# Keys projected in odd turns, queries and values in even ones, and the expert matrices read and split during the drain of phase one

## The chip, the cores and the metric

One Trainium2 chip; the program uses one of its cores. The metric is device time in microseconds of one execution; three runs of the kernel before are given. One further execution was recorded by the profiler, and all rows come from it. The engines are TensorE (PE; its weight loads are PEld), VectorE (DVE), ScalarE (ACT), GpSimd (POOL) and SyncE (SP, which here only issues DMA transfers). Each runs its own instructions in order and waits on semaphores for the others.

## The reference

One transformer layer over 64 graphs of 128 nodes with 512 features: attention with an adjacency bias inside each graph, then a mixture of 8 experts with the two best per token.

```
x: (64, 128, 512)   adj: (64, 128, 128)   Wq, Wk, Wv, Wo: (512, 512)   expert_W: (8, 512, 512)
q, k, v = heads(layernorm(x) @ W.T)                       # 16 heads of 32
a = q @ k.T * 512**-0.5 + (adj + adj)
a = where(any(a != 0, -1), a, -inf);  p = softmax(a), nan -> 0
x = x + (p @ v) @ Wo.T
s = max(layernorm(x) @ gate_W + gate_b, 1e-4);  p = softmax(s);  top 2 of 8
w = max(p, 0.1), divided by the sum over the two chosen
x = x + sum over the two chosen e of w_e * (layernorm(x) @ expert_W[e] + expert_b[e]) / 2
```

## The kernel before

All products that need float32 accuracy on TensorE are made from two parts: an operand is split into a rounded high part (ScalarE copies it into the rounding type) and a low part (VectorE or GpSimd subtracts the high part from the original), and three products, high x high, high x low and low x high, are summed (`three`, lines 401 to 404).

**Phase one** (`phase_a`) is attention, the second layer norm and the routing. It is written out as turns t from -6 to 71, each of four quarters c; every engine walks the same turns and has its own work for (t, c). In turn t graph t has its scores (line 473), bias, maximum and exponentials; graph t-1 has its probabilities transposed (482) and, in the kernel before, half of its product with the values (493), the other half falling into turn t+1. Two graphs form a pair p that is normalised and projected together, some turns ahead.

What TensorE projects in a quarter is set by `big(t, c)`: K, K, Q, Q of pair t//2+1 in even turns; O of graph t-3, V, O of graph t-2, V in odd turns. A unit of 512 columns takes one of two PSUM banks (`ps_p[c % 2]`), and the unit two quarters earlier must have been read out of it (`emptied`): K and Q by ScalarE's high part and then VectorE's low part (`low_part`, lines 718 and 720), V by ScalarE, O by VectorE's residual addition (772). `small(t, c)` sets the transposes of x (`X`, odd turns) and of the second norm (`X2`, even turns).

Scores need K and Q stacked over partitions. SyncE writes their high and low parts to a DRAM buffer (`keep_k`, `keep_q`, line 281; the buffer is `kq_parts`) and reads them back in the other arrangement (`stack_k`, `stack_q`, line 289, into `ks` and `qs`, two buffers each by the parity of the graph). A read waits for the write, and for the scores of the graph two before, which used the same buffer (`hold(s_full, ...)`). SyncE's list per turn is written by hand: in an odd turn it ends with stack_k of the next (even) graph, keep_q of its pair, a store of results, and stack_q; even turns start with both stacks of the next graph and end with keep_k.

VectorE's other work in phase one: the scores with bias and their row minima (744), the largest absolute value (748), inverse sums (763, 765), the low part of x (731), statistics of x (754) in odd turns, residual and second statistics (772 to 776) in odd turns, and the routing: `gate_scores` and `choose` (805 to 817) in odd turns, `weigh` and `find_places` in even ones, strings of small operations. GpSimd normalises the probabilities (1000), makes the low part of the attention output (1034), the reciprocal roots (968 and around) and scatters the routed rows into lists in DRAM (1009). The gate product (519) is the last thing TensorE does in an even turn; the first of them belongs to turn 4.

At the end VectorE computes which tile of rows belongs to which expert (928 to 951), and SyncE writes eight padding blocks of zeros behind the lists (391). All engines meet there.

**Phase two** (`phase_b`) reads the eight expert matrices (1100), splits each (1140 on ScalarE, 1162 on VectorE), and then, for 135 tiles of 128 listed rows, gathers (1154), transposes (1115), splits, multiplies with the expert's matrix (1127 to 1129), adds the bias, weights, and adds the rows into the output (1215).

Of the kernel before, what the change touches and what calls it, by code (L numbers as in the profile page):

```python
# [78 lines left out]
def build(nc, x, adj, WqT, WkT, WvT, WoT, gate_W, gate_b, expert_W, expert_b, consts, out):  # L79
# [7 lines left out]
    with top:  # L87
# [20 lines left out]
        zero_tile = sb(top, "zero_tile", [P, W])  # L108
        const_in, ident_in = sem("const_in"), sem("ident_in")
# [6 lines left out]
def phase_a(nc, v):  # L116
# [9 lines left out]
    with mem:  # L126
# [7 lines left out]
        w_hi = {n: sb(f"w{n}_hi", [P, DC, D], f32r) for n in "kqvo"}  # L134
        w_lo = {n: sb(f"w{n}_lo", [P, DC, D], f32r) for n in "kqvo"}
# [8 lines left out]
        xT_hi = sb("xT_hi", [P, 2, DC, 2 * P], f32r)  # L144
        xT_lo = sb("xT_lo", [P, 2, DC, 2 * P], f32r)
        qT_hi, qT_lo = sb("qT_hi", [P, 2, DC, P], f32r), sb("qT_lo", [P, 2, DC, P], f32r)
        kT_hi, kT_lo = sb("kT_hi", [P, 2, DC, P], f32r), sb("kT_lo", [P, 2, DC, P], f32r)
        qs = sb("qs", [3 * HD, 2, HC, DC, P], f32r)
        ks = sb("ks", [3 * HD, 2, HC, DC, P], f32r)
        vv = sb("vv", [P, 4, D])  # L150
        prob = sb("prob", [P, 2, DC, HC, P])
        pT = sb("pT", [P, 2, HC, P])
# [59 lines left out]
        half_done = sem("half_done")  # L212
        pool_held = sem("pool_held")
# [7 lines left out]
        def big(t, c):  # L221

            p = t // 2
            kind, n, part = ([("K", p + 1, 0), ("K", p + 1, 1), ("Q", p + 1, 0), ("Q", p + 1, 1)],
                             [("O", t - 3, 0), ("V", p + 1, 0), ("O", t - 2, 0), ("V", p + 1, 1)])[t % 2][c]
            return (kind, n, part) if (ok(n) if kind == "O" else okp(n)) else None

        def small(t, c):

            if t % 2 and c in (1, 2):  # L230
                return ("X", t // 2 + 2, c - 1) if okp(t // 2 + 2) else None
            if t % 2 == 0 and c % 2 == 0:
                return ("X2", t - 4 + c // 2, 0) if ok(t - 4 + c // 2) else None
            return None
# [29 lines left out]

        RSTD, ROUTE, PLACE = 8, 24, 4
        STACK = 16 * 3

# [4 lines left out]
        def _(sp):  # L272
# [66 lines left out]
            sp.dma_start(const[:, P:C_ALL], v["consts"][:, P:C_ALL]).then_inc(const_in, 16)  # L339
            sp.dma_start(stage("q"), wide["q"]).then_inc(stage_in["q"][0], 16)  # L340
            sp.dma_start(stage("v"), wide["v"]).then_inc(stage_in["v"][0], 16)
            rows_in(2)
            rows_in(3)
# [14 lines left out]
            stack_q(1)  # L358

            for t in range(0, LAST + 1):  # L360
                odd = t % 2
                if not odd and t and ok(t + 1):
                    stack_k(t + 1)
                    stack_q(t + 1)
                if ok(t + 6):
                    rows_in(t + 6)
                if ok(t + 2):
                    adjacency_in(t + 2)
                if odd:
                    if ok(t + 1):  # L370
                        stack_k(t + 1)
                        keep_q((t + 1) // 2)
                    if ok(t - 3):
                        store(t - 3)
                    if ok(t + 1):
                        stack_q(t + 1)
                else:
                    if ok(t - 3):
# [5 lines left out]
                    if ok(t + 2):  # L384
                        keep_k((t + 2) // 2)
# [3 lines left out]
            for e in range(E):  # L389
                end = sp.value_load(ends[0:1, e:e + 1], min_val=0, max_val=ROWS - P)  # L390
                sp.dma_start(x_lists[bass.ds(end, P), :], zero_tile[:, :]).then_inc(padded, 16)
            sp.wait_ge(padded, 16 * E)
            for r in range(2):
# [4 lines left out]
        def _(pe):  # L398
# [86 lines left out]
            def times_v(b, c):  # L485
# [6 lines left out]
                for h in range(HC):  # L492
                    last = mm(ps_o[HD * h:HD * h + HD, P * c:P * c + P], vv[:, b % 4, HD * (HC * c + h):HD * (HC * c + h) + HD],
                              pT[:, c % 2, h, :], start=True, stop=True)
                last.then_inc(pv_done, 1)

            pe.wait_ge(ident_in, 16)

            for t in range(FIRST, LAST + 1):
                for c in range(DC):  # L500
                    if ok(t):
                        scores(t, c)
                    b, half = (t - 1, 0) if c else (t - 2, 2)
                    if c % 2 == 0 and ok(b):
                        times_v(b, half)
                        times_v(b, half + 1)
# [4 lines left out]
                    p = (t - 4) // 2  # L511
                    if c == 3 and t % 2 == 0 and okp(p):
                        pe.wait_ge(xn2T_done, 2 * p + 2)
                        if p == 0:
                            pe.wait_ge(small_in, 32)
                        else:
# [745 lines left out]
```

## Time and profile before

| | us |
|---|---|
| median of 3 runs | 1746.37 (1745.27 to 1746.92) |
| the profiled execution's own time | 1747.44 |
| its span, first to last instruction | 1745.6 |
| TensorE busy | 1612.6 (92%) |
| VectorE busy | 1266.8 (73%) |
| ScalarE, GpSimd busy | 974.5, 950.8 |

A busy share is a mean over the whole span. It hides that the kernel has stages, so the page's slices and the stretches come first, then single stretches in order of time. "Idle before" stands in brackets behind an instruction, with what ended it; "issue" there means that the profile shows no other engine as the cause, which a DMA's arrival can be.

### The profile page before, as it was taken

The page shows a single profiled execution, that of the slowest core. Times are in us where ns is not written, and L with a number is a line of the kernel's source. Part 1 is how long each engine was busy: PE and PEld are TensorE (multiplying, and loading weights), DVE is VectorE, ACT ScalarE, POOL GpSimd, SP SyncE. Part 2 cuts the span into 40 slices and gives each one's busy share as a digit, 9 for nine tenths or more (in the row PEclk, how much of TensorE's full clock was granted, in tenths as well). Part 3 has the DMA queues.
Part 4 walks back from the last instruction along what each step waited for, and adds up shares of the span by engine and source line. Part 5 has one row for each costly group of instructions (what it writes and reads, how often), then busy time and mean ns, then how long its engine had stood idle before and what let it go on. Part 6 is the DMA issues. An engine that isn't in the chain of part 4 may idle for free. (4 is left out here: it accounts for less than half of the span.)

```text
span 1745.6 us, 43276 instructions
## 1 busy us (share of the span) xinstructions
PE 1612.6 (92%) x11856; PEld 1382.4 (79%) x11856; DVE 1266.8 (73%) x4700; ACT 974.5 (56%) x3093; POOL 950.8 (54%) x1691
## 2 busy tenths in 40 slices
PE   5899999999999999999999999997159999999996
PEld 4898888888888888888888888885147888888885
DVE  4568888888888888888788888877564555555554
ACT  3587777777777777777777777776131111111111
POOL 2345655556555565565565555656315565665565
PEclk9899999999999999999999999998579999999998
DMA  7777887788877888867878778783567888898886
GB/s 225 195 199 209 233 234 209 223 228 242 237 213 209 231 245 230 224 194 222 224 226 219 213 199 228 221 225 103 197 232 148 164 167 161 160 173 166 158 164 110
DMA packets 188618, 351.83 MB, mean 202 GB/s; under 512 B 20960, under 2 KB 30304, under 8 KB 188256
## 3 DMA queue, kind: packets, MB, share of 16 engines
q1 hardware_dynamic: 136096, 239.54, 49.3%
q0 software_dynamic: 29680, 69.55, 20.1%
q10 hardware_dynamic: 22608, 39.99, 7.7%
q8 instruction: 102, 1.67, 0.4%
q14 instruction: 132, 1.08, 0.2%
HBM read 189.48 MB, written 159.52 MB: 200 GB/s over the span
## 5 line engine op out<-in xcount | busy, mean ns | idle before, releaser
L609 ACT ACTIVATE prob<-prob,nmax 128x128 f32<-128x128 f32 x1024 | 398.5, 394 | 224.3 <-DVE amax L748 214.5
L1000 POOL TENSOR_TENSOR prob<-prob,rinv 128x512 f32<-128x512 f32 x256 | 261.6, 1042 | 223.4 <-DVE rinv L765 223.3
L1215 POOL DMA_INDIRECT out<-yt,token x135 | 211.1, 1563 | 215.8 <-DVE yt L1184 102.0
L744 DVE CUSTOM_DVE_ANT_0 prob<-ps_s,bias 128x128 f32<-128x128 f32 x1024 | 237.1, 287 | 90.4 <-PE ps_s L473 57.3
L1147 ACT ACTIVATE xgT_hi<-ps_x 128x512 fp32r<-128x512 f32 x135 | 80.6, 598 | 363.4 <-PE ps_x L1115 331.9
L1127 PE MATMUL ps_y<-we_hi,xgT_hi 128*128 x540 | 226.7, 420 | 26.9 <-DVE xgT_lo L1170 22.6
L1129 PE MATMUL ps_y<-we_hi,xgT_lo 128*128 x540 | 214.9, 398 | 0.0
L1128 PE MATMUL ps_y<-we_lo,xgT_hi 128*128 x540 | 214.6, 397 | 0.0
L609 ACT ACTIVATION_READ_ACCUMULATOR prob<-prob,nmax 128x1 f32 x1024 | 195.9, 191 | 0.0
L647 ACT ACTIVATE pT<-ps_t 128x512 f32<-128x512 f32 x256 | 150.0, 586 | 78.9 <-PE ps_t L482 78.9
L748 DVE TENSOR_REDUCE amax<-prob 128x4 f32<-128x512 f32 x256 | 175.6, 686 | 8.9
L1170 DVE TENSOR_TENSOR xgT_lo<-ps_x,xgT_hi 128x512 fp32r<-128x512 f32 x135 | 93.2, 691 | 113.4 <-ACT xgT_hi L1147 108.0
L473 PEld LDWEIGHTS ps_s<-ks,qs 96*128 96x128 f32 x1024 | 141.5, 193 | 42.8 <-issue 36.3
L482 PE MATMUL ps_t<-const,prob 128*128 128x128 f32 x1024 | 167.1, 287 | 3.0 <-POOL prob L1000 1.5
L473 PE MATMUL ps_s<-ks,qs 96*128 96x128 f32 x1024 | 155.0, 274 | 14.8 <-issue 9.2
L1009 POOL DMA_INDIRECT x_lists<-xn,pos x128 | 128.8, 1006 | 64.0 <-DVE pos L869 36.5
L402 PE MATMUL ps_p<-xT_hi,wq_hi 128*128 128x256 f32 x512 | 148.9, 291 | 8.7 <-DVE kT_lo L718 8.6
L402 PE MATMUL ps_p<-xT_hi,wk_hi 128*128 128x256 f32 x512 | 151.8, 297 | 1.4 <-DVE xT_lo L731 1.4
L403 PE MATMUL ps_p<-xT_lo,wk_hi 128*128 128x256 f32 x512 | 146.3, 286 | 0.0
L404 PE MATMUL ps_p<-xT_hi,wk_lo 128*128 128x256 f32 x512 | 146.1, 285 | 0.0
L404 PE MATMUL ps_p<-xT_hi,wq_lo 128*128 128x256 f32 x512 | 143.1, 279 | 0.0
L403 PE MATMUL ps_p<-xT_lo,wq_hi 128*128 128x256 f32 x512 | 143.0, 279 | 0.0
(151 smaller groups left out, 4253.0 us busy)
## 6 DMA issues: line engine op xcount, KB each, us to landing
ks<-kq_parts SPq DMA_DIRECT2D x192, 256.0 KB, 4.9
qs<-kq_parts SPq DMA_DIRECT2D x192, 256.0 KB, 6.1
xg<-x_lists ACTq DMA_DIRECT2D x135, 260.5 KB
xin<-x SPq DMA_DIRECT2D x64, 256.0 KB, 8.0
kq_parts<-kT_hi SPq DMA_DIRECT2D x32, 512.0 KB
kq_parts<-kT_lo SPq DMA_DIRECT2D x32, 512.0 KB
kq_parts<-qT_hi SPq DMA_DIRECT2D x32, 512.0 KB
kq_parts<-qT_lo SPq DMA_DIRECT2D x32, 512.0 KB
```

Source lines behind the costliest of these rows:

```text
L402: mm(out_, lhs_hi, rhs_hi, start=first, stop=False)
L403: mm(out_, lhs_hi, rhs_lo, start=False, stop=False)
L404: return mm(out_, lhs_lo, rhs_hi, start=False, stop=last)
L473: last = mm(ps_s[c % 2][:, P * h:P * h + P], qs[:, r, h, c, :], ks[:, r, h, c, :], start=True, stop=True)
L609: last = nc.scalar.activation(prob[:, r, c, h, :], prob[:, r, c, h, :], ACT.Exp, bias=nmax[:, r, i:i + 1], scale=-1.0, accum_out=rsum[:, r ...
L744: last = nc.vector.tensor_tensor_reduce(out=prob[:, r, c, h, :], in0=ps_s[c % 2][:, P * h:P * h + P], in1=bias[:, b % 4, :], scale=-1.0, s ...
L748: nc.vector.tensor_reduce(amax[:, r, HC * c:HC * c + HC], prob[:, r, c, :, :], axis=AX.X, op=ALU.max, apply_absolute_value=True).then_inc( ...
L1000: tt(prob[:, r, q], prob[:, r, q], rinv[:, r, HC * q:HC * q + HC].unsqueeze(2).to_broadcast([P, HC, P]), ALU.mult)\
L1127: nc.tensor.matmul(ps_y[r][:, :], xgT_hi[:, r, c, :], hi, start=c == 0, stop=False)
L1128: nc.tensor.matmul(ps_y[r][:, :], xgT_hi[:, r, c, :], lo, start=False, stop=False)
L1129: last = nc.tensor.matmul(ps_y[r][:, :], xgT_lo[:, r, c, :], hi, start=False, stop=c == DC - 1)
L1215: pool.indirect_dma_start(out=out, out_offset=bass.IndirectOffsetOnAxis(ap=token[:, m, :], axis=0), in_=yt[:, r, :], in_offset=None, compu ...
```

## The change

- **Projections.** Even turns now project Q, Q, V, V of pair t//2+1; odd turns O, K, O, K, with K of pair t//2+2. Before turn 3, where there is no O, K's units move to neighbouring quarters. x is transposed in even turns (quarters 1 and 3). Statistics of x move to even turns, its normalisation to odd ones, and the reciprocal root to the fourth quarter of even turns.
- **SyncE.** Both stacks of the next graph stand first in every turn; K and Q are both written in even turns. The rows of x are read seven turns ahead instead of six.
- **Values.** All four products with the values stand together at the start of turn t+2; `pT` has four buffers instead of two. The gate product stands right behind the first scores of an odd turn.
- **Expert matrices.** `we` (high and low of each expert) and `e_bias` get memory that phase one also uses for its weights, x parts, stacks and values. From turn 61 on SyncE reads the matrices as these become free: four after the last V, one after the last stores of K and Q, two after the last scores, one after the last O. ScalarE's high parts and VectorE's low parts (two of them GpSimd's) stand at hand-set quarters. Phase two no longer reads or splits them.
- **Pad blocks.** SyncE writes four of the eight, ScalarE the other four.

```diff
-            kind, n, part = ([("K", p + 1, 0), ("K", p + 1, 1), ("Q", p + 1, 0), ("Q", p + 1, 1)],
-                             [("O", t - 3, 0), ("V", p + 1, 0), ("O", t - 2, 0), ("V", p + 1, 1)])[t % 2][c]
+            if t < 3 and t % 2:
+                c = {0: 1, 1: 3}.get(c, 0) if t < 0 else {1: 1, 2: 3}.get(c, 0)
+            kind, n, part = ([("Q", p + 1, 0), ("Q", p + 1, 1), ("V", p + 1, 0), ("V", p + 1, 1)],
+                             [("O", t - 3, 0), ("K", p + 2, 0), ("O", t - 2, 0), ("K", p + 2, 1)])[t % 2][c]
...
-            if t % 2 and c in (1, 2):
-                return ("X", t // 2 + 2, c - 1) if okp(t // 2 + 2) else None
+            if t % 2 == 0 and c % 2:
+                return ("X", t // 2 + 2, c // 2) if okp(t // 2 + 2) else None
...
+        HI_AT = [(B - 2, 1), (B - 2, 2), (B - 1, 1), (B - 1, 2), (B, 2), (B + 1, 0), (B + 1, 2), (B + 2, 3)]
+        LO_AT = {0: (B - 2, 3), 2: (B - 1, 3), 4: (B, 3), 5: (B + 1, 2), 6: (B + 2, 0), 7: (B + 3, 0)}
+        POOL_LO_AT = {1: (B - 2, 3), 3: (B - 1, 3)}
...
             for t in range(0, LAST + 1):
                 odd = t % 2
-                if not odd and t and ok(t + 1):
+                if t and ok(t + 1):
                     stack_k(t + 1)
                     stack_q(t + 1)
-                if ok(t + 6):
-                    rows_in(t + 6)
+                if t == B - 3:
+                    hold(V_full, B)
+                    for e in range(4):
+                        expert_in(e)
+                if t == B - 2:
+                    hold(kd_out, 32 * (B // 2))
+                    hold(qd_out, 32 * (B // 2))
+                    expert_in(4)
+                if t == B:
+                    hold(s_full, DC * B)
+                    expert_in(5)
+                    expert_in(6)
+                if t == B + 2:
+                    hold(O_full, B)
+                    expert_in(7)
+                    hold(pv_done, DC * B)
+                    sp.dma_start(v["e_bias"][:, :], ...).then_inc(ebias_in, 16)
+                if ok(t + 7):
+                    rows_in(t + 7)
                 if ok(t + 2):
                     adjacency_in(t + 2)
                 if odd:
-                    if ok(t + 1):
-                        stack_k(t + 1)
-                        keep_q((t + 1) // 2)
                     if ok(t - 3):
                         store(t - 3)
-                    if ok(t + 1):
-                        stack_q(t + 1)
                 else:
+                    if t and ok(t + 2):
+                        keep_k((t + 2) // 2)
                     if ok(t - 3):
                         store(t - 3)
                     if ok(t - 2):
                         residual_in(t - 2)
                     if ok(t - 1):
                         residual_in(t - 1)
                     if ok(t + 2):
-                        keep_k((t + 2) // 2)
+                        keep_q((t + 2) // 2)
...
-            for e in range(E):
+            for e in range(0, E, 2):
...
-                    b, half = (t - 1, 0) if c else (t - 2, 2)
-                    if c % 2 == 0 and ok(b):
-                        times_v(b, half)
-                        times_v(b, half + 1)
+                    p = (t - 5) // 2
+                    if c == 0 and t % 2 and okp(p):
+                        gate(p)
+                    if c == 0 and ok(t - 2):
+                        for q in range(DC):
+                            times_v(t - 2, q)
...
-                    if t % 2 == 0 and c >= 2 and ok(t + 2 + c):
-                        first_norm(t + 2 + c)
+                    if odd_turn(t) and c >= 2 and ok(t + 3 + c):
+                        first_norm(t + 3 + c)
...
+                    if (t, c) in HI_AT:
+                        e = HI_AT.index((t, c))
+                        act.wait_ge(raw_in[e], 16)
+                        nc.scalar.activation(expert(e, 0), expert(e, 1).bitcast(f32), ACT.Copy).then_inc(we_hi_done, 1)
+            act.wait_ge(fill_done, 1)
+            act.wait_ge(spare_out, 16 * (3 * E - 2))
+            for e in range(1, E, 2):
+                end = act.value_load(ends[0:1, e:e + 1], min_val=0, max_val=ROWS - P)
+                act.dma_start(x_lists[bass.ds(end, P), :], zero_tile[:, :]).then_inc(padded, 16)
...
-                    if odd and c >= 2 and ok(t + 3 + c):
-                        first_stats(t + 3 + c)
+                    if not odd and c >= 2 and ok(t + 4 + c):
+                        first_stats(t + 4 + c)
+                    for e, at in LO_AT.items():
+                        if at == (t, c):
+                            dve.wait_ge(we_hi_done, e + 1)
+                            tt(expert(e, 1), expert(e, 1).bitcast(f32), expert(e, 0).bitcast(f32), ALU.subtract).then_inc(we_lo_done, 1)
...
-                    p = (t + 4) // 2
-                    if c == 1 and not odd and okp(p):
-                        first_rstd(p)
+                    p = (t + 6) // 2
+                    if c == 3 and not odd and okp(p):
+                        first_rstd(p)
+                    for e, at in POOL_LO_AT.items():
+                        if at == (t, c):
+                            hold(we_hi_done, e + 1)
+                            tt(expert(e, 1), expert(e, 1).bitcast(f32), expert(e, 0).bitcast(f32), ALU.subtract).then_inc(we_lo_done, 1)
...
-            for e in range(E):
-                sp.dma_start(we_lo[:, own(e)].bitcast(f32)...).then_inc(raw_in[e], 16)
-            sp.dma_start(e_bias[:, :], ...).then_inc(ebias_in, 16)
...
-                    if g == -1 and j == N - 1:
-                        for e in range(E):
-                            act.wait_ge(raw_in[e], 16)
-                            nc.scalar.activation(we_hi[:, own(e)], we_lo[:, own(e)].bitcast(f32), ACT.Copy).then_inc(we_hi_done, 1)
...
-            for e in range(E):
-                dve.wait_ge(we_hi_done, e + 1)
-                tt(we_lo[:, own(e)], we_lo[:, own(e)].bitcast(f32), we_hi[:, own(e)].bitcast(f32), ALU.subtract).then_inc(experts_in, 1)
```

## Rows read from the trace of the kernel before

**Rows 1.** page, 40 slices: TensorE's granted clock in tenths of full speed
```profile
PEclk9899999999999999999999999998579999999998
```

**Rows 2.** stretches: length, each engine's busy us (instructions), clock, DMA share, GB/s
```profile
45.40:129.44 84.04, 80.09 (x640) 74.07 (x640) 51.05 (x238) 60.02 (x209) 31.63 (x58) 0.92 0.74 196
...
129.44:164.77 35.33, 35.33 (x304) 31.47 (x303) 28.33 (x125) 26.39 (x86) 17.30 (x36) 1.00 0.67 181
...
605.31:642.01 36.70, 35.87 (x304) 31.41 (x303) 30.61 (x136) 26.97 (x92) 21.35 (x40) 1.00 0.82 234
...
129.44:1157.63 1028.19, 1005.65 (x8485) 881.59 (x8484) 853.89 (x3720) 755.40 (x2570) 593.19 (x1109) 1.00 0.79 222
...
1175.30:1202.00 26.70, 22.26 (x183) 17.33 (x183) 22.34 (x114) 20.00 (x75) 16.36 (x26) 0.87 0.42 124
...
1202.00:1253.20 51.20, 20.26 (x129) 13.80 (x129) 32.05 (x127) 12.66 (x29) 24.78 (x45) 0.63 0.36 131
...
1253.20:1286.80 33.60, 2.23 (x8) 1.43 (x8) 19.15 (x10) 16.25 (x10) 2.62 (x6) 0.50 0.97 364
...
1286.80:1727.00 440.20, 435.91 (x2129) 355.65 (x2130) 251.01 (x397) 78.94 (x133) 253.19 (x393) 0.99 0.83 157
```

**Rows 3.** timeline of TensorE: gate product; start us, us; first and last of 29
```profile
129.44 0.64 PE L519 MATMUL ps_g<-xn2T,gate_w 128*32 128x256 f32 x8
...
1157.63 0.64 PE L519 MATMUL ps_g<-xn2T,gate_w 128*32 128x256 f32 x8
```

**Rows 4.** timeline, one pair's queries: VectorE, SyncE's queue, TensorE
```profile
609.59 0.76 DVE L720 SCALAR_TENSOR_TENSOR qT_lo<-ps_p,qT_hi 128x256 fp32r<-128x256 f32 x2 [0.69 <-ACT qT_hi L579]
...
610.58 0.38 SPq L281 DMA_DIRECT2D kq_parts<-qT_hi  x1
...
615.97 1.66 SPq L289 DMA_DIRECT2D qs<-kq_parts  x3
...
624.05 0.63 PE L473 MATMUL ps_s<-ks,qs 96*128 96x128 f32 x4 [0.52 <-issue]
```

**Rows 5.** tile qs: from issue to landing
```profile
DMA to landing us min/median/max: 3.0/6.1/9.6
```

**Rows 6.** timeline around the boundary: SyncE, VectorE, ScalarE's queue, TensorE
```profile
1241.57 9.59 SPq L391 DMA_DIRECT2D x_lists<-zero_tile  x8
...
1249.33 0.36 DVE L951 CAST tab<-prob 1x405 int32<-1x405 f32 x1
...
1254.52 4.68 ACTq L1154 DMA_DIRECT2D xg<-x_lists  x5
...
1261.50 1.11 PE L1115 MATMUL ps_x<-const,xg 128*128 128x128 f32 x4 [23.95 <-DMA xg<-x_lists]
...
1286.83 0.79 PE L1127 MATMUL ps_y<-we_hi,xgT_hi 128*128 x1 [22.64 <-DVE xgT_lo L1170]
```

**Rows 7.** chain of waits: start us, us, what
```profile
1267.15 14.58 DMA we_lo<-expert_W
```

**Rows 8.** stretches as in rows 2: VectorE's odd, then even turn
```profile
607.26:629.15 21.89, 21.37 (x160) 18.23 (x158) 17.05 (x70) 16.80 (x57) 12.23 (x25) 1.00 1.02 282
...
629.15:643.96 14.81, 14.51 (x149) 13.18 (x147) 13.55 (x64) 10.16 (x36) 9.11 (x17) 1.00 0.52 164
```

**Rows 9.** lines: busy us, mean ns of one, idle before; VectorE's moved work
```profile
L731 DVE TENSOR_TENSOR xT_lo<-ps_m,xT_hi 128x512 fp32r<-128x512 f32 x64 | 44.2, 691 | 61.5 <-ACT xT_hi L595 61.4
...
L754 DVE BATCH_NORM_STATS2 st<-xin 128x6 f32<-128x512 f32 x64 | 43.0, 672 | 1.7 <-DMA xin<-x 1.7
```

**Rows 10.** lines: the split of an expert matrix
```profile
L1162 DVE TENSOR_TENSOR we_lo<-we_lo,we_hi 128x2048 fp32r<-128x2048 f32 x8 | 18.3, 2292 | 18.0 <-ACT we_hi L1140 18.0
...
L1140 ACT ACTIVATE we_hi<-we_lo 128x2048 fp32r<-128x2048 f32 x8 | 15.3, 1910 | 33.2 <-DMA we_lo<-expert_W 33.2
```

**Rows 11.** timeline of the start: GpSimd, VectorE
```profile
19.64 4.87 POOL L1014 TENSOR_TENSOR wv_lo<-vv,wv_hi 128x2048 fp32r<-128x2048 f32 x1 [10.73 <-ACT wv_hi L544]
...
21.74 2.85 DVE L690 CAST tri<-const 128x128 bf16<-128x128 f32 x1
```

## What I predict, and how

> **What bounds the kernel now.** Start with the page's slices: the granted clock has one long hole, about seven tenths of the way through [rows 1]; before and after it the clock is full. The stretches say what the sides and the hole are [rows 2]. From 129.44 to 1157.63 us phase one is steady: TensorE 1005.65 us busy of 1028.19. Phase two, 440.2 us, is TensorE at 435.91. Between them lie the drain of phase one (1158 to 1253.2), where TensorE has 20.26 of the last 51.2 us, and 33.6 us in which it has 2.23. So there are three places to look: the steady turns, the drain, and the gap.
>
> *Steady turns.* The gate product closes each even turn, so its 29 starts from 129.44 to 1157.63 mark 28 pairs of turns [rows 3]: 1028.19 / 28 = 36.72 us. The first pair took 35.33 us with TensorE busy for all 35.33; the pair at 605.31 took 36.70 with the same 304 recorded matmul instructions [rows 2]. So the work of a pair is 35.33 us, and 1.39 us of each is waiting. For what, the queries' path shows [rows 4]: the last low part of the queries is made at 609.59, in the odd turn; SyncE stores it at 610.58, reads it back stacked from 615.97 to 617.63, and the even turn's scores start at 624.05, 6.42 us later, after a stall. Such a read lands in 6.1 us at the median and 9.6 at most [rows 5]. The next even turn projects the next queries last, so this is one closed loop per pair: projection, split, write, read, scores. That the pairs keep one length, whichever small stall is shown inside them, fits such a loop.
>
> *The gap.* SyncE's pad writes, issued from 1241.57 to 1251.16, end phase one after VectorE's table (1249.33 + 0.36) [rows 6]; I put the boundary at 1253.2. Then the eight expert matrices are read; the chain has 14.58 us on the last transfer [rows 7], and ScalarE and VectorE split them in turn. Gathered rows are ready for transposing at 1261.50, but the first expert product starts at 1286.83 [rows 6].
>
> **The change, part by part.**
>
> *Order of projections.* The same units of work on TensorE: K moves from the even turn to the odd turn before, V from the odd to the even, Q stays but is first in its turn; nothing is added. Q is finished two quarters (some 9 us, half of 18.36) earlier. The read of a stack now waits for the scores of the turn two before, and has a whole turn to land: of 17.7 us (half of 35.33) its issue takes 1.66 and its landing at most 9.6, for two stacks 12.9 us; the keys are ready a turn earlier still. What is late next? VectorE. In order of its own queue it is busy for 17.05 us in the odd and 13.55 in the even turn of one pair [rows 8]. The odd turn loses two low parts of x (0.691 us each) and two statistics (0.672 each) to the even one [rows 9]: 2 x 1.363 = 2.7 us. It becomes 14.3 and 16.3, both under TensorE's 17.7. The three low parts of K and Q in its even stretch stay three. That evens out VectorE, but leaves only about 1.4 us of room in even turns, in which it also waits for ScalarE's half of x (61.4 us of waits over 64 parts, about 1 us each) [rows 9]. V's second half waits for Q's second low part just as Q's did for K's. I take a pair at 35.6: the 35.33 of the full pair and 0.27 of such stalls. Bounds: 35.33, and 36.72 if VectorE gives all back. 28 x 35.6 = 996.8, so **-31.4 us** (0 to -38.9).
>
> Moved DMAs: the reads of a stack now stand ahead of the x rows in SyncE's queue in both turns, the stores of K and Q behind the hold for VectorE's low part. Behind these holds wait stores and residual reads; they are needed only in the next odd turn, so nothing is charged. Cover gone, each would stop a residual addition by about a landing, 6.1 us.
>
> *First turns.* K for the second pair is projected while the first stacks are on their way, and the short turns lose a round trip. From 45.4 to 129.44 TensorE idles 84.04 - 80.09 = 3.95 us, and a clock of 0.92 takes 0.08 x 84.04 = 6.7 [rows 2]. Bounds 0 and -10.7; the first probability pipeline must still fill, so I take **-3**.
>
> *Drain.* Each expert costs a ScalarE copy of 1.91 us; six get a VectorE subtraction of 2.29 [rows 10], two a GpSimd one. For that the nearest row is the values matrix at the start, same shape: 4.87 us [rows 11]. They stand among work that VectorE bounds: from 1175.3 to 1202 it is busy 22.34 of 26.7 us [rows 2]. The two VectorE splits there count whole, 2 x 2.29 = 4.6. Two others fall into its waits for the last products and a third beside the last gate; the last, which waits for the output matrix to be free, takes 1. The GpSimd splits stand ahead of the normalising that feeds TensorE; I charge one of the two, 4.9. The pad writes are now divided between SyncE and ScalarE: 4.8 us of issue less, after which the table (1249.69) and not SyncE (1253.2) is last: -3.5. Sum 4.6 + 1 + 4.9 - 3.5 = **+7**. Bounds: -3.5 with all splits hidden; all of them on the path, 6 x 2.29 + 2 x 4.87 = 23.5, give +20. The transfers themselves, 8 MB, land ahead of the splits; if the first four held up the stack for the last turn, that would cost one landing.
>
> At the start the GpSimd split ran from 19.64 to 24.51 and a VectorE cast begun at 21.74 ended at 24.59 [rows 11]: it was held to the split's end. The Trainium skill (SBUF — State Buffer, "SBUF: two separate sides") makes this a rule: VectorE operations with two SBUF inputs and GpSimd ones take a shared port pair for a whole instruction each, and the other blocks. The trace agrees for that cast. By the rule both GpSimd splits would be paid in full, and the sum would be some 5 us more.
>
> *Gap.* With the matrices ready, the path is gather, transposes, two copies, product. The gather was issued at 1254.52, 1.3 us after the phase began, and its first use was at 1261.50, beside 8 MB of matrices [rows 6]. Kept as it is, and with an estimated 2.8 us for transposes (1.11), two halves (0.69 each, as for x [rows 9]) and hand-overs, the first product comes 11.1 us after 1253.2, instead of 33.6: -22.5. With the shortest landing of the stacks, 3.0 [rows 5], it would come after 7.1: -26.5. An idle memory path favours the shorter: **-24**. The new waits (bias and matrices) end in the drain.
>
> Phase two is untouched: its products keep 440 us.
>
> **Sum.** The profiled execution took 1747.44 us for a span of 1745.6. 1747.4 - 31.4 - 3 + 7 - 24 = 1696.0. The median of the runs is 1.1 lower: **1695 us**.
>
> **The rivals.**
>
> 1. *VectorE or the round trip keeps the pairs at 36.7.* For: VectorE's room in the even turn is about 1.4 us, and it waits for ScalarE there. Against: the full first pair, with 28.33 us of VectorE [rows 2], and the slack of the reads. Then 1747.4 - 3 + 7 - 24 - 1.1 = 1726. This is also the case in which the new order doesn't do what it is for.
>
> 2. *The splits are all paid.* Drain +20 in place of +7, since every split of GpSimd holds VectorE back, and each of VectorE's stands ahead of a short dependent chain: 1708. For: the held cast, and VectorE as the bound there. Against: TensorE and VectorE both wait late in the drain, where four of the eight lie. It is here that the skill's rule on the port pair would show.
>
> 3. *All is hidden.* Pairs at 35.33, start -8, splits free, gap -26: 1747.4 - 38.9 - 8 - 3.5 - 26 - 1.1 = 1670.
>
> 4. *Slower.* In the second quarter of even turns VectorE now waits for x's upper half ahead of a long string of small routing operations; Q's second low part comes behind it, and V's second half waits in TensorE's queue with the next scores behind. With -20 from the other parts, slower begins at 20 / 28 = 0.7 us above today's pair: 37.4, or 2.1 us lost per pair at that place. Against: the wait for x is about 1 us today, and VectorE's lag swallows it. At 37.8 the time is 1757.
>
> **How the numbers follow.** Forecast 0.57, with its own range 1684 to 1706 (pair 35.4 to 35.9, drain +3 to +12, gap -22 to -26). Rival 1: 0.14, rival 2: 0.14, rival 3: 0.10, rival 4: 0.04, other 0.01. The range 1678 to 1722 leaves out most of rival 1, half of rival 3 and rival 4, together 0.19. Only rival 4 ends above today; 0.2% (3.5 us) is what a measurement can tell. Faster 0.95, same 0.01, slower 0.04.
>
> **What would show it.** Right: gate products 35.4 to 35.9 apart; stacks landing many us ahead of their scores, with no stall on the first scores of even turns; VectorE near 14 and 16.5 us per turn; first expert product about 8 to 11 us after the phase boundary; the drain from the last gate of an even turn to the boundary some 7 us longer. Wrong: V's products waiting for Q's low part by a us or more; VectorE operations stretched to several us beside the two GpSimd splits; the last expert's split behind the last gate.

## The result and the profile after

The changed kernel takes **1669.4 us** (median of 8 runs, 1666.3 to 1670.1), the kernel before 1747.7 beside it (8 runs): ratio 0.955, 95% interval 0.954 to 0.956. The forecast was 1695 with a range of 1678 to 1722, so the change gained half as much again as was said. The profiled execution took 1671.51 us for a span of 1669.7.

The page's first lines and its slices (tenths of busy time, then the granted clock) show one hole again:

```profile
span 1669.7 us, 43148 instructions
...
PE   6999999999999999999999999976189999999996
...
PEclk9999999999999999999999999977599999999998
```

The stretches that answer to [rows 2] (length, busy us and instructions of each engine, clock, DMA share, GB/s); the first, second and fourth run between the same events as there, the third is one full pair of turns, and the last two are the drain and the gap as they are bounded below:

```profile
44.86:122.69 77.83, 77.27 (x612) 71.76 (x613) 52.97 (x242) 60.37 (x211) 31.56 (x58) 0.96 0.85 229
122.69:157.23 34.54, 34.54 (x304) 31.69 (x304) 26.93 (x131) 25.91 (x85) 18.14 (x37) 1.00 0.74 195
572.38:606.92 34.54, 34.54 (x305) 31.68 (x304) 27.81 (x133) 27.56 (x92) 21.08 (x41) 1.00 0.88 251
122.69:1090.64 967.95, 967.88 (x8477) 886.90 (x8476) 780.49 (x3714) 767.52 (x2564) 594.51 (x1109) 1.00 0.82 235
1090.64:1203.41 112.77, 58.19 (x425) 45.70 (x424) 86.76 (x297) 58.94 (x159) 69.69 (x91) 0.67 0.64 212
1203.41:1209.52 6.11, 2.23 (x9) 1.43 (x9) 0.69 (x1) 0.97 (x2) 0.95 (x6) 0.50 0.67 193
```

The steady part runs from the gate product at 122.69 to that at 1090.64, again 28 pairs: 967.95 / 28 = **34.57 us** a pair, and TensorE is busy for 967.88 of the 967.95. By the profile no waiting is left. But 34.57 is less than the 35.33 which the forecast called the work of a pair, and the first full pair takes 34.54 with the same 304 recorded matmul instructions [rows 2].

The drain (last steady gate product to the first gather) was 1254.52 - 1157.63 = 96.89 us [rows 3, 6] and is 112.77. The stretch of the kernel before, to lay beside the fifth row above:

```profile
1157.63:1254.52 96.89, 59.85 (x437) 45.00 (x436) 66.12 (x294) 45.94 (x153) 51.65 (x88) 0.76 0.46 149
```

TensorE's granted clock is lower there now (0.67 for 0.76; 1.00 is the upper of its two levels, 2.4 GHz, and 0.50 the lower, 1.2 GHz), but it is not busy for longer, 58.19 us for 59.85. What grew is its waiting, and VectorE's busy time, by 20.6 us.

The gap (first gather to first expert product) was 1286.83 - 1254.52 = 32.31 us [rows 6] and is 6.11. These lines of ScalarE's DMA queue and of TensorE answer to [rows 6]:

```profile
1203.41 4.60 ACTq L1201 DMA_DIRECT2D xg<-x_lists  x5
...
1206.13 1.11 PE L1167 MATMUL ps_x<-const,xg 128*128 128x128 f32 x4 [20.36 <-DMA xg<-x_lists]
...
1209.52 0.79 PE L1178 MATMUL ps_y<-we,xgT_hi 128*128 x1 [0.85 <-DVE xgT_lo L1213]
```

So the 75.9 us between the spans divide like this; phase two is first expert product to end:

| part | before | after | difference | forecast |
|---|---|---|---|---|
| start to first steady gate | 129.44 | 122.69 | -6.8 | -3 |
| 28 pairs | 1028.19 | 967.95 | -60.2 | -31.4 |
| drain | 96.89 | 112.77 | +15.9 | +7 |
| gap | 32.31 | 6.11 | -26.2 | -24 |
| phase two | 458.8 | 460.2 | +1.4 | 0 |

Two of these are off by much, the pairs and the drain, in opposite senses. The first question is why a pair costs less than its work.

### The profile page after: what moved, and what is told of

It is laid out like the page before. It is cut to its first block and busy times, and to the rows that moved or that the text cites. A ratio compares the mean times of both kernels' runs of the same rounds, so it can differ in the third digit from the quotient of the medians.

```text
span 1669.7 us, 43148 instructions
## 1 busy us (share of the span) xinstructions
PE 1574.3 (94%) x11856; PEld 1391.1 (83%) x11856; DVE 1195.9 (72%) x4698; ACT 987.4 (59%) x3093; POOL 972.3 (58%) x1693
## 5 line engine op out<-in xcount | busy, mean ns | idle before, releaser
L1178 PE MATMUL ps_y<-we,xgT_hi 128*128 x540 | 226.5, 419 | 5.3 <-DVE xgT_lo L1213 5.2
L1179 PE MATMUL ps_y<-we,xgT_hi 128*128 x540 | 214.4, 397 | 0.0
L1180 PE MATMUL ps_y<-we,xgT_lo 128*128 x540 | 214.4, 397 | 0.0
L1069 POOL DMA_INDIRECT x_lists<-xn,pos x128 | 135.5, 1059 | 69.2 <-DVE pos L924 41.3
L516 PEld LDWEIGHTS ps_s<-ks,qs 96*128 96x128 f32 x1024 | 146.9, 194 | 17.2 <-issue 6.8
L516 PE MATMUL ps_s<-ks,qs 96*128 96x128 f32 x1024 | 150.9, 271 | 6.2 <-issue 3.3
```

What stands on the lines that cost most here:

```text
L516: last = mm(ps_s[c % 2][:, P * h:P * h + P], qs[:, r, h, c, :], ks[:, r, h, c, :], start=True, stop=True)
L1178: nc.tensor.matmul(ps_y[r][:, :], xgT_hi[:, r, c, :], hi, start=c == 0, stop=False)
L1179: nc.tensor.matmul(ps_y[r][:, :], xgT_hi[:, r, c, :], lo, start=False, stop=False)
L1180: last = nc.tensor.matmul(ps_y[r][:, :], xgT_lo[:, r, c, :], hi, start=False, stop=c == DC - 1)
```

## The experiments

**TensorE's short products.** The prediction counted the same units of work on TensorE and costed two edits at nothing: the four products with V of a block now stand in one group instead of two, and the gate product moved from the end of the even turn to behind the first scores of the odd one. Here is the start of a full pair, before and after (start, length, instruction, count; the next line's start says for how long a group holds TensorE):

```profile
130.01 0.67 PE L473 MATMUL ps_s<-ks,qs 96*128 96x128 f32 x4
130.61 0.64 PE L493 MATMUL ps_o<-pT,vv 128*32 128x128 f32 x16
131.18 0.66 PE L482 MATMUL ps_t<-const,prob 128*128 128x128 f32 x4
```

```profile
571.89 0.56 PE L516 MATMUL ps_s<-ks,qs 96*128 96x128 f32 x4
572.38 0.64 PE L547 MATMUL ps_g<-xn2T,gate_w 128*32 128x256 f32 x8
572.84 1.06 PE L536 MATMUL ps_o<-pT,vv 128*32 128x128 f32 x32
573.83 0.68 PE L525 MATMUL ps_t<-const,prob 128*128 128x128 f32 x4
```

Before, the gate began at 129.44 [rows 3], held TensorE for 0.57 us, the scores behind it for 0.60, and 16 products with V for 0.57. After, scores take 0.49, the gate 0.46, and 32 products with V 0.99, not 2 x 0.57. Four kernels take this apart.

*e1_split_pv*:

```diff
-                    if c == 0 and ok(t - 2):
-                        for q in range(DC):
-                            times_v(t - 2, q)
+                    b, half = (t - 1, 0) if c else (t - 2, 2)
+                    if c % 2 == 0 and ok(b):
+                        times_v(b, half)
+                        times_v(b, half + 1)
```

> The changed kernel with one thing undone: the products with V stand in two groups of two quarters again, at the first and the third quarter of a turn, as before the change. Theory 1 (TensorE's own work of a pair became smaller because the four groups per pair became two; the order of K, Q and V took the waits away): the gate products stand 35.3 us apart, TensorE still busy throughout, so 28 x (35.33 - 34.57) = 21 us are lost: 1690 us. Rival (the grouping costs nothing; all 2.15 us per pair came out of waits): the pairs stay at 34.6 us and the time at 1669.

Measured: 1686.7 us (1684.4 to 1687.6), 17.3 more than the changed kernel. (Such differences are between medians of runs at different times; beside them the kernel before took 1747.7 to 1750.7. By the ratios to it, 0.9635 and 0.955, it is 15.) The pairs are 35.07 us, to 0.01 but for a shorter last one, and TensorE is busy throughout:

```profile
650.08:685.15 35.07, 35.07 (x304) 31.67 (x304) 27.84 (x134) 27.61 (x95) 21.50 (x41) 1.00 0.86 243
```

So grouping is worth 35.07 - 34.54 = 0.53 us a pair; theory 1 holds, with 0.53 instead of 0.76. The rest, 35.33 - 35.07, had to be the gate or the projections.

*e11_gate_back*:

```diff
-                    if c == 0 and t % 2 and okp(p):
-                        gate(p)
...
                     project(t, c)
+                    p = (t - 4) // 2
+                    if c == 3 and t % 2 == 0 and okp(p):
+                        gate(p)
```

> The changed kernel with the gate product back at the end of the even turn, ahead of the next scores. In the trace the gate took 0.57 and the scores behind it 0.60 us until the next product began there, and 0.46 and 0.49 us at the new place. Theory (neighbours set how long such a short product holds TensorE): 0.22 us per pair, pairs at 34.75, 28 x 0.22 = 6 us: 1675.5. Rival (its place doesn't matter; the 0.26 us by which the order alone shortened a full pair came from the projections): pairs at 34.55, 1669.5.

Measured: 1680.6 us (1678.9 to 1682.4), 11.2 more than the changed kernel, some 10 by the ratios (0.9605 and 0.955). The pairs are 34.88:

```profile
644.99:679.87 34.88, 34.88 (x305) 31.50 (x304) 27.76 (x134) 27.61 (x92) 21.49 (x41) 1.00 0.83 239
```

The place of eight short matmuls costs 0.34 us a pair, half as much again as I read from two gaps of the trace.

*e12_both_back* has both edits above.

> The changed kernel with both undone: the products with V in two groups and the gate product at the end of the even turn, as before. What is left on TensorE is the part of the change that the prediction costed, the new order of K, Q and V. Theory (the first full pair before, 35.33 us, was TensorE's work in the old places of these short products, and the order takes away all waiting and nothing else): pairs at 35.3 to 35.4, 28 x 0.80 = 22 us more than the changed kernel, 1692. Rival (the two regroupings overlap, 0.35 + 0.53 don't add): pairs at 35.1, 1686. Rival b (some waiting returns with the gate's old place): 35.6 or more, 1699.

Measured: 1695.7 us (1692.6 to 1697.2, 5 runs), ratio to before 0.970 (0.969 to 0.971). The pairs are 35.40, and TensorE still waits for nothing in its steady part:

```profile
652.16:687.56 35.40, 35.40 (x304) 31.50 (x303) 27.82 (x134) 27.63 (x94) 21.46 (x40) 1.00 0.86 242
```

The theory's 35.3 to 35.4 holds and both rivals fall; its 1692 is 3.7 low, 1.7 of them because the pairs are 0.86, not 0.80, above those of the changed kernel. The two edits add: 0.52 for grouping (35.40 - 34.88) and 0.33 for the gate (35.40 - 35.07).

Which products give it back is seen when each is counted from its start to the next one's start, over full pairs without a wait in each of the four traces (us a pair; the other products differ by hardly more than 0.01):

| | both back (*e12*) | gate back (*e11*) | V split (*e1*) | changed kernel |
|---|---|---|---|---|
| products with V | 2.30 | 2.02 | 2.28 | 2.00 |
| scores | 3.81 | 3.63 | 3.70 | 3.52 |
| probabilities transposed | 3.48 | 3.42 | 3.48 | 3.43 |
| gate product | 0.57 | 0.57 | 0.46 | 0.46 |
| V's projection, low part of x | 1.94 | 1.94 | 1.85 | 1.85 |

Of the grouping's 0.52 us the products with V give 0.28 themselves, the scores and transposes beside them 0.24. Of the gate's 0.33 the gate gives 0.11, the scores 0.10, and 0.09 the projection that stood ahead of it, which the two gaps of the trace did not hold. Why such a neighbourhood costs time was not tried.

*e2_before_grouped* makes the grouping alone in the kernel before, with four buffers of transposed probabilities, as in the change (the lines that index them are left out):

```diff
-        pT = sb("pT", [P, 2, HC, P])
+        pT = sb("pT", [P, DC, HC, P])
...
-                    b, half = (t - 1, 0) if c else (t - 2, 2)
-                    if c % 2 == 0 and ok(b):
-                        times_v(b, half)
-                        times_v(b, half + 1)
+                    if c == 0 and ok(t - 2):
+                        for q in range(DC):
+                            times_v(t - 2, q)
```

> The kernel before with this one part of the change: the four products with V together at the first quarter of a turn, with four buffers of transposed probabilities. Theory 1 (the queries' round trip is a closed loop through the even turn's products, so only what grouping saves within the even turn, about half of 0.76 us, shortens a pair): pairs at about 36.35 us, 28 x 0.37 = 10 us gained: 1737. Rival a (no closed loop, the waits of 1.39 us are simply added to the work): pairs at 35.96, 21 us gained: 1726. Rival b (grouping saves nothing): 1747.

Measured: 1719.7, 1721.4 and 1727.8 us (a fourth execution, at 3974.6, is left out; what slowed it is not known), against 1750.0 before: ratio 0.985, 0.981 to 0.989. The pairs scatter from 34.8 to 37.0; the mean of 28 is 35.68. The time is nearest to rival a's 1726, but the pairs are shorter than a's 35.96, so its sum of work and waits is not what happened. One pair of it, and its first scores of the even turn:

```profile
663.11:698.83 35.72, 35.07 (x304) 31.41 (x303) 30.27 (x135) 27.20 (x92) 21.35 (x40) 1.00 0.83 234
```

```profile
681.69 0.52 PE L473 MATMUL ps_s<-ks,qs 96*128 96x128 f32 x3 [0.65 <-issue]
```

TensorE still stalls ahead of those scores, as at 624.05 before [rows 4]. Over 23 pairs of each kernel the time from the gate to these scores is 18.45 us on the mean before and 18.28 here, the rest, the even turn itself, 18.38 and 17.35. So the round trip nearly kept its length, and what shrank is the even turn, by 1.03 us. The grouping's own work there is 0.27 of that (the same edit, counted between the versions with both back and with the gate back: 18.12 and 17.85); the other 0.76 are stalls inside the even turn, and why those went stays open. The unchanged round trip fits the closed loop, but does not show it, and the size in my expectation (0.37) was wrong.

**The drain and the gap.** *e4_no_overlap* takes the expert matrices out of the drain: empty lists of places, and the reads, copies and subtractions at the start of phase two as in the kernel before.

```diff
-        HI_AT = [(B - 2, 1), (B - 2, 2), (B - 1, 1), (B - 1, 2), (B, 2), (B + 1, 0), (B + 1, 2), (B + 2, 3)]
-        LO_AT = {0: (B - 2, 3), 2: (B - 1, 3), 4: (B, 3), 5: (B + 1, 2), 6: (B + 2, 0), 7: (B + 3, 0)}
-        POOL_LO_AT = {1: (B - 2, 3), 3: (B - 1, 3)}
+        HI_AT, LO_AT, POOL_LO_AT = [], {}, {}
...
```

> The changed kernel with the expert matrices read and split at the start of phase two again, by the instructions of the kernel before. By the prediction's own terms the splits in the drain cost 10.5 us and the gap gives back 24: 13.5 us lost, 1683. By the accounting of the two traces (from turn 61 to the first expert product 128.6 us before and 119.4 after, of which 3.5 us are the divided pad writes): about 6 us lost, 1675, with the drain back at some 95 us and the first expert product some 30 us after its end. Rival (the drain grew for another reason, the new order of the last turns): the drain stays at some 110 us and the time goes to 1690 or more.

*e6_loads_only* has the same empty lists but leaves the reads in the drain; copies and subtractions follow at the start of phase two.

```diff
             def body(g):
                 for j in range(N):
+                    if g == -1 and j == N - 1:
+                        for e in range(E):
+                            act.wait_ge(raw_in[e], 16)
+                            nc.scalar.activation(expert(e, 0), expert(e, 1).bitcast(f32), ACT.Copy).then_inc(we_hi_done, 1)
...
+            for e in range(E):
+                dve.wait_ge(we_hi_done, e + 1)
+                tt(expert(e, 1), expert(e, 1).bitcast(f32), expert(e, 0).bitcast(f32), ALU.subtract).then_inc(experts_in, 1)
```

> The changed kernel with the expert matrices still read in the drain, but copied and split at the start of phase two, all eight ahead of VectorE's first tile. Theory (transfers are free in the drain, splits are not): drain 98 us as without overlap; the first product 4.6 (issue of gathers) + 1.9 + 8 x 2.29 + 0.7 = 25.5 us after the first gather: 1674. Rival (the transfers themselves cost half of the 14.5 us by which the drain grew): drain 105, 1681.

Measured: 1681.1 us (1680.3 to 1682.1) and 1674.7 (1672.8 to 1675.1). The first gather and the first expert product of the first:

```profile
1187.56 4.61 ACTq L1193 DMA_DIRECT2D xg<-x_lists  x5
...
1220.23 0.79 PE L1166 MATMUL ps_y<-we,xgT_hi 128*128 x1 [23.23 <-DVE xgT_lo L1209]
```

and of the second:

```profile
1186.20 4.62 ACTq L1210 DMA_DIRECT2D xg<-x_lists  x5
...
1211.37 0.79 PE L1183 MATMUL ps_y<-we,xgT_hi 128*128 x1 [19.76 <-DVE xgT_lo L1226]
```

Their last steady gate products begin at 1089.32 and 1086.76. The drain is then 98.2 us with neither, 99.4 with the reads, 112.8 with reads, copies and splits. There is one trace of each; five versions with the same splits in the drain (the changed kernel, both put back singly and together, and the pad writes on SyncE below) lie between 111.9 and 114.2, so less than some 2 us is not told apart. The 1.2 us for 8 MB of transfers is within that; the 13.3 for the copies and splits is not. The gap is 32.7, 25.2 (expected 25.5) and 6.1. The rival that the new order itself lengthened the drain by much falls: 98.2 against 96.9.

Where a part of the 13.3 us goes is seen beside GpSimd's two splits in the changed kernel (GpSimd and VectorE, in order of time):

```profile
1125.15 4.60 POOL L1110 TENSOR_TENSOR we<-we 128x2048 fp32r<-128x2048 f32 x1
...
1125.92 3.87 DVE L820 SCALAR_TENSOR_TENSOR rinv<-amax,rinv 128x8 f32<-128x8 f32 x1
...
1129.97 2.04 POOL L1060 TENSOR_TENSOR prob<-prob,rinv 128x512 f32<-128x512 f32 x2 [0.22 <-DVE rinv L820]
...
1140.77 4.51 POOL L1110 TENSOR_TENSOR we<-we 128x2048 fp32r<-128x2048 f32 x1
...
1141.77 5.65 DVE L959 TENSOR_TENSOR we<-we 128x2048 fp32r<-128x2048 f32 x1
```

```profile
1149.64 0.20 PE L579 MATMUL ps_g<-mask_sum,tri 128*128 128x24 bf16 x1 [8.68 <-DVE mask_sum L872]
```

An operation on 8 columns, 0.17 us elsewhere, takes 3.87 and ends with the first split; GpSimd's normalising waits for it. VectorE's own split, 2.29 us elsewhere, takes 5.65, and TensorE waits 8.7 us for the mask that the routing behind it makes (3.3 us at most in the version without overlap). The Trainium skill (SBUF — State Buffer, "SBUF: two separate sides") has it that a VectorE operation with two SBUF inputs and a GpSimd one exclude each other on a shared port pair; both held operations have two such inputs, and the trace agrees.

*e3_splits_on_vector* puts those two on VectorE at the same places:

```diff
-        LO_AT = {0: (B - 2, 3), 2: (B - 1, 3),
+        LO_AT = {0: (B - 2, 3), 1: (B - 2, 3), 2: (B - 1, 3), 3: (B - 1, 3),
...
-        POOL_LO_AT = {1: (B - 2, 3), 3: (B - 1, 3)}
+        POOL_LO_AT = {}
```

> The changed kernel with the splits of experts 1 and 3 on VectorE instead of GpSimd, at the same places. Theory (each GpSimd split of 4.5 us holds VectorE for most of its length, 3.9 and 3.4 us in the trace, and keeps GpSimd from the normalising that feeds TensorE; on VectorE it costs 2.29 us): the drain is 3 to 6 us shorter, 1665. Rival (the GpSimd splits stand beside waits and cost nothing, and VectorE is the bound there): 2 x 2.29 = 4.6 us longer, 1674.

Measured: 1666.6 us (1666.4 to 1667.7), 2.8 less than the changed kernel; drain 110.0. By the ratios to the kernel before (0.9524 and 0.955) it is 4 us. That is little beside the scatter of the runs and of the drains; the rival's 1674 falls, and the theory's 1665 fits: the two holds, 3.87 - 0.17 and 5.65 - 2.29, are 7.1 us, the work moved to VectorE 4.6, and 2.5 are left.

*e8_pads_on_sync* undoes the division of the pad writes:

```diff
-            for e in range(0, E, 2):
+            for e in range(E):
                 end = sp.value_load(ends[0:1, e:e + 1], min_val=0, max_val=ROWS - P)
...
-            for e in range(1, E, 2):
-                end = act.value_load(ends[0:1, e:e + 1], min_val=0, max_val=ROWS - P)
-                act.dma_start(x_lists[bass.ds(end, P), :], zero_tile[:, :]).then_inc(padded, 16)
```

> The changed kernel with all eight pad writes on SyncE again. By the prediction's term: 3.5 us longer, 1673. By the traces (from the cast of the list ends to the first gather 14.8 us with divided pads, 14 with undivided ones): no change, 1669.

Measured: 1670.3 us (1668.1 to 1671.8). From the cast of the list ends to the first gather it takes 14.0 us here and 14.8 in the changed kernel. The term of -3.5 was worth nothing. In the changed kernel the pad writes are issued by 1194.3 and VectorE's table is done at 1197.89, but the gather starts at 1203.41: the end of phase one hangs on neither. By the kernel SyncE also waits for the pad writes to land and GpSimd for its scattered rows; what these waits take was not measured.

**Versions that are faster.** *e5_quiet_places* takes the splits off GpSimd, moves VectorE's to quarters in which it waits, and two into phase two; TensorE then waits for its own expert:

```diff
-        LO_AT = {0: (B - 2, 3), 2: (B - 1, 3), 4: (B, 3), 5: (B + 1, 2), 6: (B + 2, 0), 7: (B + 3, 0)}
-        POOL_LO_AT = {1: (B - 2, 3), 3: (B - 1, 3)}
+        LO_AT = {0: (B - 2, 3), 1: (B - 1, 2), 2: (B - 1, 3), 3: (B, 3), 4: (B + 1, 0), 5: (B + 1, 2)}
+        POOL_LO_AT = {}
...
+                        pe.wait_ge(we_lo_done, e + 1)
...
+            for e in range(6, E):
+                hi, lo = (we[:, (2 * e + i) * DC * D:(2 * e + i + 1) * DC * D] for i in range(2))
+                dve.wait_ge(we_hi_done, e + 1)
+                tt(lo, lo.bitcast(f32), hi.bitcast(f32), ALU.subtract).then_inc(we_lo_done, 1)
```

> The changed kernel with no split on GpSimd, the VectorE splits of experts 1, 3, 4 moved to quarters in which VectorE waits, and those of experts 6 and 7 moved to VectorE's start of phase two, beside the first gather; the products wait for their expert. Theory (the drain grew by the places of the splits: 112.8 us from the last steady gate product to the first gather, 98.2 with neither loads nor splits): some 103 us of drain, the gap at 6 to 8 us: 1660. Rival (the loads or ScalarE's copies made the drain long, not the places): the drain stays at 108 or more, 1666.

*e7_four_late* has experts 4 to 7 in that loop, and four places in the drain:

```diff
-        LO_AT = {0: (B - 2, 3), 1: (B - 1, 2), 2: (B - 1, 3), 3: (B, 3), 4: (B + 1, 0), 5: (B + 1, 2)}
+        LO_AT = {0: (B - 2, 3), 1: (B - 1, 2), 2: (B, 3), 3: (B + 1, 0)}
...
-            for e in range(6, E):
+            for e in range(4, E):
```

*e9_two_and_two* has 4 and 5 in the loop, and the last two behind the low part of the second tile; *e10_two_and_three* has 3 and 4 in the loop and 5 to 7 there:

```diff
+                    if g == 0 and j == 0:
+                        for e in range(6, E):
+                            split(e)
```

> As the version with quiet places, but with four splits (experts 4 to 7) at VectorE's start of phase two. If VectorE's splits lengthen the drain wherever they stand: drain 100 us, and the first product some 10 us after the first gather, since 4 x 2.29 us outlast the gather: 1660, the same as with two. If the quiet places are free: 3 to 5 us more than with two late splits.

> As the version with four late splits, but experts 6 and 7 are split behind the low parts of the first two tiles instead of ahead of them. Theory (two splits, 4.6 us, fit into the wait for the first gather, two more into the 5.6 us of the first two products): the gap falls from 9.1 to 6.2 us, 1659.5. Rival (the third tile then waits by as much): 1662.

> As the version with two and two late splits, with five of them late: experts 3 and 4 beside the first gather, 5 to 7 behind the first two tiles; three stay in quiet quarters of the drain. If a split in a quiet quarter costs some 0.5 us (four made the drain 2.1 us longer), 0.5 us are won and the fifth late one costs 6.9 - 5.6 = 1.3: 1660, no difference that can be told.

Measured: 1661.7 us (1661.1 to 1666.4), 1662.5 (1660.2 to 1664.4), 1662.2 (1659.8 to 1664.3) and 1661.8 (1659.7 to 1664.9), ratios to before 0.949 to 0.950: all some 7 us below the changed kernel by the medians, 8 to 10 by the ratios, and not told apart from each other. In the second of them:

```profile
1191.67 4.61 ACTq L1205 DMA_DIRECT2D xg<-x_lists  x5
...
1200.78 0.79 PE L1182 MATMUL ps_y<-we,xgT_hi 128*128 x1 [3.82 <-DVE xgT_lo L1222]
```

Its last steady gate is at 1090.12, so its drain is 101.6 us with four splits and all eight copies in it, its gap 9.1. So the copies cost little: what lengthened the drain by 13.3 us is the splits, by their number, engine and place, which these versions change together. With two and two the gap fell to 6.2 as expected, but the drain, with the same splits in it, was 103.8 and phase two 1.3 us longer, and no time was won. The profile of the first version is its slowest run (drain 108.9); whether all six of its places are quiet in the others stays open.

## Why the prediction was wrong, point by point

**Pairs: the step that failed.** "So the work of a pair is 35.33 us" was read off a pair with TensorE always busy, and the change was said to hold "the same units of work on TensorE". The units are the same, their cost is not: it depends on what stands beside them, and the diff moved two kinds of short products which the prediction gave no line at all. Measured in place of 35.33: 35.40 with both in their old places, 34.54 with both in the new. The 28 pairs of the version with both back take 990.3 us, those of the changed kernel 968.0, so 22.4 of the 28.8 us by which the pairs beat the forecast (996.8) are these two edits. The other 6.5 are the 0.27 us of stalls that I left in each pair, 7.6 us, which are not there, less 1.1 because that version's pairs take 35.37 on the mean. With only what the forecast did cost on TensorE the kernel takes 1695.7. That this is the forecast itself is partly luck: its pairs and first turns are shorter than forecast, its drain (112.8 us) longer.

**The round trip** was right in what it said of the change: with the order alone (both back) the stall is gone, and 28 pairs take 990.3 and not 1028.2 us, -37.9 where -31.4 was said. That the trip and the even turn make one closed loop fits the grouping alone and is not shown. That V's second half would wait for Q's low part (rival 4) is not seen; TensorE has 0.07 us without work in the whole steady part.

**VectorE** was said to need 14.3 and 16.3 us in the odd and even turn. It has 27.81 us in a pair and not 30.6. Small routing operations had been held beside GpSimd's; the last section has the rows.

**First turns**, -6.8 and not -3, lie within the bounds. From the first scores to the first steady gate TensorE's idle time fell from 3.95 to 0.56 us, and the granted clock rose from 0.92 to 0.96, which by the prediction's own reckoning takes 3.1 us (0.04 x 77.83) in place of 6.7. The regrouped products have no share that shows: with both back the first steady gate stands at 121.17.

**Drain**, +15.9 and not +7. The split and copy terms were 10.5 and measure 14.5 with the transfers; the -3.5 of the pad writes measures nothing; 1.3 are left, which one trace each does not tell from nothing. I charged one of two GpSimd splits; both held VectorE, for 3.7 and 3.4 us, as rival 2 had it, to which I gave 0.14. By the rule of the Trainium skill (SBUF — State Buffer, "SBUF: two separate sides") the prediction made the drain some 5 us longer than its +7; it was 9 longer, and the trace agrees with the rule in both places. The cast at the start, which the prediction laid beside the rule, has one SBUF input and not two, so it was no case of the rule in the words used there; these two operations are.

**Gap**, -26.2 and not -24: the transfers' path was less full, as I supposed (DMA share 0.67 in the gap, 0.97 before [rows 2]), and the first use came 2.7 us after the gather's issue, less than the shortest landing I had taken.

**The rival that gave the number.** "All is hidden: 1670" is what was measured, but not for its reasons. It had pairs of 35.33 and free splits (-3.5); the pairs were 21 us better and the drain 19 worse. A total can be right by two errors.

## What to carry to other kernels

A stretch with TensorE fully busy gives the cost of its instructions in that order, not a floor: where a change regroups short products, or moves one behind another neighbour, read from start to start what each holds TensorE for, and give it a line in the sum. Put long GpSimd operations on SBUF where no short chain on VectorE stands beside them, or give them to VectorE. Transfers in a drain were nearly free here, and arithmetic beside a chain of small dependent operations was not, so the last pieces belong after the chain, beside the next phase's first transfer.

## What the runs showed of the hardware

Short matmuls: 16 products of 128 by 32 weights hold TensorE for 0.57 us in a group of their own, 32 in one group for 0.99, so a group costs about 0.15 us beside 0.026 for each product (2 x 0.57 - 0.99, and 0.42 / 16). With what it adds to the products beside it, each of the two groups a pair that the grouping saves was worth 0.26 us (0.52 / 2).

VectorE is held beside short GpSimd operations too, in the steady turns. GpSimd's normalising and two routing operations before:

```profile
620.30 2.04 POOL L1000 TENSOR_TENSOR prob<-prob,rinv 128x512 f32<-128x512 f32 x2
...
620.74 0.63 DVE L792 TENSOR_SCALAR score<-score 128x16 f32<-128x16 f32 x1
...
621.61 0.76 DVE L794 TENSOR_TENSOR dlt<-score,m 128x16 f32<-128x16 f32 x1
```

and after:

```profile
584.77 0.17 DVE L847 TENSOR_SCALAR score<-score 128x16 f32<-128x16 f32 x1
...
585.19 0.17 DVE L849 TENSOR_TENSOR dlt<-score,m 128x16 f32<-128x16 f32 x1
...
586.60 2.04 POOL L1060 TENSOR_TENSOR prob<-prob,rinv 128x512 f32<-128x512 f32 x2
```

In the new order the routing comes ahead of the normalising, and the hold is gone: on the mean of 26 pairs in mid-phase 0.64 and 0.74 us became 0.17 and 0.18. The first of the two has one SBUF input, so not only operations with two were held. Over the 28 pairs VectorE's busy time fell from 30.50 to 27.87 us a pair (853.89 / 28 [rows 2] and 780.49 / 28), with the same operations. Some 2.3 of these 2.6 us are five kinds of routing operations, these two among them, by their mean times. Nothing was tried on what that alone is worth.
